# Where the casts and turns of the last activation tiles stand between two weight tiles of a quantised matmul with residual

### What does this kernel compute?

```python
lora_delta = lora_B @ lora_A * (32.0 / 64)
cb = codebook / jnp.clip(jnp.max(jnp.abs(codebook)), 1e-08)
scale = jnp.exp(scale_log)
wg = (weight + lora_delta).reshape(O, I // 128, 128)
normalized = wg / scale
idx = jnp.searchsorted((cb[:-1] + cb[1:]) * 0.5, normalized, side='left')
quantized = cb[idx]
w = stop_gradient(quantized - normalized) + normalized
return x + x @ ((w * scale).reshape(O, I) + lora_delta).T
```

### What does the change do?

The third low-rank term is computed half by half, around the subtraction of the second half of weight tile 0, where keep-warm matmuls stood; the keep-warm matmuls ahead of cell (0,2) are gone, and the wait for the bank with them, which the cell itself has. Weight tile 1 is turned after six instead of four slices of cell (0,2). ScalarE instead of GpSimd fills tile 1 with the lowest code. VectorE turns each of the activation tiles 5 to 11 one step earlier in its list. The casts of tiles 12 to 15 stand between the splits of weight tile 1. GpSimd normalises weight tile 2 and fills it after the low part of tile 12, not after those of 13 and 14; VectorE adds tile 2's low-rank term before the turn of tile 15 and before turning out cell (0,2).

```diff
@@ TensorE
-            def low_rank_first(j):
+            def low_rank_first(j, halves=(0, 1)):
...
-                last.then_inc(s_delta, 1)
+                if halves[-1] == 1:
+                    last.then_inc(s_delta, 1)
...
             cell_half(0, 0, 0)
-            keep_warm(1, 7)
+            keep_warm(1, 9)
             turn_weight(0, 1)
+            low_rank_first(2, (0,))
             subtract_wh(0, 1)
-            keep_warm(1, 4)
+            low_rank_first(2, (1,))
             cell_half(0, 0, 1)
             for h in range(2):
                 cell_half(0, 1, h)
-            low_rank_first(2)
-            pe.wait_ge(s_evac, 1)
-            keep_warm(0, 6)
-            cell_half(0, 2, 0)
+            cell_part(0, 2, range(0, 6))
             turn_weight(1, 0)
-            cell_part(0, 2, range(4, 6))
+            cell_part(0, 2, range(6, 7))
             subtract_wh(1, 0)
-            cell_part(0, 2, range(6, 8))
+            cell_part(0, 2, range(7, 8))
             turn_weight(1, 1)
@@ ScalarE
+            x_hi(4)
             w_hi(0, 0)
-            x_hi(4)
             w_low(0, 0)
-            for k in range(4, TH):
-                first_mask(1, k)
+            first_mask(1, 4)
             x_hi(5)
+            first_mask(1, 5)
+            first_mask(1, 6)
             x_hi(6)
+
+            act.wait_ge(s_s0, 2)
+            nc.scalar.copy(v[:, 1, :].rearrange("p (k a d) -> p k a d", k=KT, a=NA),
+                           scaled0[:, 1, :, :].unsqueeze(3).to_broadcast([P, KT, NA, Q])).then_inc(s_init1, 1)
+            x_hi(7)
             mask(1, 0)
-            mask(1, 1)
             w_hi(0, 1)
-            x_hi(7)
+            x_hi(8)
             w_low(0, 1)
-            for k in range(2, TH):
+            for k in range(1, TH):
                 mask(1, k)
-                if k < 6:
-                    x_hi(6 + k)
-            for h in range(2):
-                w_hi(1, h)
-                w_low(1, h)
-            for n in range(12, NX):
-                x_hi(n)
+                if k < 4:
+                    x_hi(8 + k)
+            w_hi(1, 0)
+            w_low(1, 0)
+            x_hi(12)
+            w_hi(1, 1)
+            x_hi(13)
+            w_low(1, 1)
+            x_hi(14)
+            x_hi(15)
@@ VectorE
                     add_low_rank(1, 1)
+                    x_turn(5)
                 if k in (3, 5):
-                    x_turn(5 if k == 3 else 6)
+                    x_turn(6 if k == 3 else 7)
             finish(0, 1)
-            x_turn(7)
+            x_turn(8)
             for k in range(TH):
                 for h in range(2):
                     pick(1, k, h)
-                if k < 4:
-                    x_turn(8 + k)
-                if k == 4:
+                if k < 3:
+                    x_turn(9 + k)
+                if k == 3:
                     evacuate(0, 0)
             for h in range(2):
                 finish(1, h)
             evacuate(0, 1)
-            for n in range(12, NX):
+            for n in range(12, 15):
                 x_turn(n)
-            evacuate(0, 2)
             for h in range(2):
                 add_low_rank(2, h)
+            x_turn(15)
+            evacuate(0, 2)
@@ GpSimd
-            for n in range(4):
+            for n in range(5):
                 x_lo(n)
-            begin(1)
-            x_lo(4)
             normalise(1)
-            for n in range(5, NX - 2):
+            for n in range(5, 13):
                 x_lo(n)
+            normalise(2)
             begin(2)
-            x_lo(NX - 2)
-            normalise(2)
-            x_lo(NX - 1)
+            for n in range(13, NX):
+                x_lo(n)
```

More of the change, by code:

```diff
@@ L130, in cond_residual_kernel @@
         s_xT, s_xh, s_xl = sem("x_transposed"), sem("xh_ready"), sem("xl_ready")
+        s_init1 = sem("second_codes_begun")
         s_minus, s_wd = sem("minus_identity_ready"), sem("wh_subtracted")
@@ L250, in _ @@
                     last.then_inc(s_bt, 1)
-            def low_rank_first(j):
+            def low_rank_first(j, halves=(0, 1)):
                 if j >= 2:
                     pe.wait_ge(s_sum, 2 * (j - 1))
-                for h in range(2):
+                for h in halves:
                     last = nc.tensor.matmul(acc[:, BANK_D + 2 * (j % 2) + h, :], bfull[:, j, :], aw[0:R, N * h:N * (h + 1)],
                                             start=True, stop=True)
-                last.then_inc(s_delta, 1)
+                if halves[-1] == 1:
+                    last.then_inc(s_delta, 1)
             def low_rank(j):
@@ L577, in pick @@
                 if k == 0 and h == 0:
-                    dve.wait_ge(s_init, j + 1)
+                    if j == 1:
+                        dve.wait_ge(s_init1, 1)
+                    else:
+                        dve.wait_ge(s_init, max(j, 1))
                 if k >= 1:
```

### What did one profiled run look like?

How to read it: one execution, slowest core, us unless ns; L and a number is a source line. 1 busy time by engine, 2 the same in 40 slices (tenths; PEclk the granted TensorE clock), 3 DMA queues, 4 the chain that set the end, 5 groups by cost and what they waited for, 6 DMA issues and landing times.

```text
span 235.9 us, 2630 instructions
## 1 busy us (share of the span) xinstructions
PE 209.4 (89%) x919; PEld 167.8 (71%) x919; DVE 146.8 (62%) x249; ACT 98.4 (42%) x110; POOL 66.9 (28%) x41
## 2 busy tenths in 40 slices
PE   0950788999937999999999999999999999999993
PEld 0510566678825888888888888888888888888893
DVE  0999999996009943866486648664866488421110
ACT  3679779804827304530453045304530453000000
POOL 1189888920999104000400040004000300000000
PEclk9999999999995999999999999999999999999999
DMA  5999999990004440730003438300044440001455
GB/s 125 223 232 225 226 228 227 230 208 3 0 0 89 92 89 0 178 90 0 3 8 81 97 83 178 89 0 3 4 86 95 86 89 0 0 0 36 100 108 114
DMA packets 47100, 21.96 MB, mean 93 GB/s; under 512 B 37744, under 2 KB 45936, under 8 KB 47088
## 3 DMA queue, kind: packets, MB, share of 16 engines
q1 hardware_dynamic: 44768, 21.51, 42.8%
q10 hardware_dynamic: 2320, 0.30, 0.8%
HBM read 13.41 MB, written 8.39 MB: 92 GB/s over the span
## 4 chain that ended last, share of the span: by engine, by line
PE 77%; DVE 9%; POOL 4%; issue 3%; ACT 3%; DMA 1%; ACTq 1%; DVEq 0%
PE acc L315 23%; PE acc L317 22%; PE acc L316 22%; DVE v L583 4%; POOL xl L724 3%; PE acc L286 3%; ACT masks L410 1%; DVE xt_whole L565 1%; DMA logs<-in_L_cond_scale_log_dram 1%; PE acc L275 1%; PE acc L269 1%; PE acc L268 1%; PE acc L334 1%; PE acc L333 1%; PE acc L332 1%
## 5 line engine op out<-in xcount | busy, mean ns | idle before, releaser
L315 PE MATMUL acc<-xh,wh 128*128 128x512 f32 x248 | 99.9, 403 | 6.0 <-DVE osb L612 5.3
L317 PE MATMUL acc<-xh,wl 128*128 128x512 f32 x248 | 98.4, 397 | 0.0
L316 PE MATMUL acc<-xl,wh 128*128 128x512 f32 x248 | 98.3, 396 | 0.0
L583 DVE COPY_PREDICATED v<-masks,acc 128x512 f32<-128x512 int32 x112 | 74.2, 726 | 14.0 <-ACT masks L410 12.9
L410 ACT ACTIVATE masks<-un,nthr 128x1024 f32<-128x1024 f32 x49 | 55.7, 1152 | 27.5 <-DVE v L583 21.3
L315 PEld LDWEIGHTS acc<-xh,wh 128*128 128x128 f32 x248 | 47.6, 192 | 16.9 <-DVE osb L612 5.7
L317 PEld LDWEIGHTS acc<-xh,wl 128*128 128x128 f32 x248 | 47.5, 192 | 10.3
L316 PEld LDWEIGHTS acc<-xl,wh 128*128 128x128 f32 x248 | 47.6, 192 | 9.5
L612 DVE STREAM_TRANSPOSE osb<-acc 128x512 f32<-128x512 f32 x31 | 22.2, 715 | 49.1 <-PE acc L317 49.1
L724 POOL TENSOR_TENSOR xl<-xt_whole,xh 128x1024 fp32r<-128x1024 f32 x16 | 38.0, 2394 | 13.0 <-ACT xh L393 13.0
L718 POOL TENSOR_TENSOR un<-un,rscale 128x1024 f32<-128x1024 f32 x7 | 13.3, 1901 | 93.5 <-DVE un L573 93.5
(11 more groups left out here) (68 smaller groups left out, 99.5 us busy)
## 6 DMA issues: line engine op xcount, KB each, us to landing
out_dram<-osb SPq DMA_DIRECT2D x60, 128.0 KB, 2.5
un<-in_L_cond_weight_dram SPq DMA_DIRECT2D x32, 128.0 KB, 3.6
xraw<-in_x_dram SPq DMA_DIRECT2D x24, 128.0 KB, 4.6
osb<-in_x_dram SPq DMA_DIRECT2D x24, 128.0 KB, 6.4
xh_landing<-in_x_dram SPq DMA_DIRECT2D x16, 128.0 KB, 7.8
a_whole<-in_L_cond_lora_A_dram SPq DMA_DIRECT2D x2, 256.0 KB, 4.8
v<-in_L_cond_lora_B_dram SPq DMA_DIRECT2D x4, 64.0 KB, 2.6
out_dram<-osb SPq DMA_DIRECT2D x4, 64.0 KB, 2.0
```

The source lines that it names most:

```text
L315: nc.tensor.matmul(acc[:, n % 2, :], wh[:, j % 2, k, :], xh[:, k, toks], start=k == 0, stop=False)
L316: nc.tensor.matmul(acc[:, n % 2, :], wh[:, j % 2, k, :], xl[:, k, toks], start=False, stop=False)
L317: last = nc.tensor.matmul(acc[:, n % 2, :], wl[:, j % 2, k, :], xh[:, k, toks], start=False, stop=k == KT - 1)
L583: nc.vector.copy_predicated(v_half(j, h), m.bitcast(I32), codes[:, k + 1, j, :, h].unsqueeze(2).unsqueeze(3) .to_broadcast([P, NA, KH, Q]) ...
```

### How fast was the old version?

| | before |
|---|---|
| median time | 238.44 us |
| the profiled execution's own time | 237.67 us |
| its span | 235.9 us |
| PE busy (share of the span) | 209.4 us (89%) |
| DVE busy | 146.8 us (62%) |
| ACT busy | 98.4 us (42%) |
| POOL busy | 66.9 us (28%) |
| cast of one activation tile, ACT | 1046 ns |
| turn of one activation tile, DVE | about 1.23 us |
| low part of one activation tile, POOL | 2394 ns |
| filling a weight tile with the lowest code, POOL | 1082 ns |

### Faster or slower?

Change in run time: -3.6%.

The changed kernel takes 230.03 us (median of 4 runs, 229.12 to 230.39) against 238.57 us (median of 4 runs, 237.86 to 238.93): a ratio of 0.964 with a 95% interval of 0.9603 to 0.9677. That is 8.5 us less. The profiled execution has 229.12 us and a span of 227.3 us, 8.6 us under the span of before.

A forecast was written before the change was run, and what follows sets the result against it. The prediction took TensorE to set the end, with almost no idle time behind the two places changed. Gains of 1.8 + 5.3 + 1.9 = 9.0 us gave 229.5 us, range 227.5 to 233.5.

The forecast's parts named there:

- The wait goes: 5.3 us: Ahead of cell (1,2): TensorE's 5.28 us wait for cell (1,0) to be turned out disappears, gaining 5.3 us.
- The chain that the prediction laid out: Ahead of cell (1,2): low part 12 ends near 57.2 us, normalisation near 59.1, mask, picks and turn-out near 64.3.
- The part that it gave to the casts: Ahead of cell (1,2): late casts left GpSimd idle 10.40 us, delaying normalisation; cast 12 between the splits brings it forward.
- The clock term: Behind the wait for cell (1,2): nine matmuls take 0.23 instead of 0.43 us, gaining 1.9 us.
- The first term: Ahead of cell (0,2): GpSimd loses a 1.04 us fill and casts come a step earlier, gaining about 1.8 us.
- The two dangers: VectorE delaying weight tile 1 (less gain), and the clock dropping after the unfilled wait ahead of cell (0,2) (240.5 us).
- VectorE's denser list: At weight tile 1: its finish moves from 49.8 to about 51.3 us, slack under 1 us, so less gain.
- The way to the other side: Unfilled wait ahead of cell (0,2) lowers the clock for two cells, giving 240.5 us; chance of slower overall 0.03.

### Why was the prediction right, with two of its reasons wrong?

The forecast was 229.5 us in a range of 227.5 to 233.5, from a sum of 1.8 + 5.3 + 1.9 = 9.0 us. Measured were 230.03 us and 8.5 us.

**Main cause of the outcome.** TensorE stood still for 5.3 us ahead of cell (1,2), the third cell of weight tile 1, because VectorE had placed the turn-out of cell (1,0) behind the first picks of weight tile 2, and these waited by way of a mask for GpSimd to normalise tile 2. GpSimd worked its list in order and had two low parts, a fill and a third low part ahead of that normalisation. With only the normalisation moved up to stand right behind the low part of tile 12, the kernel before fell from 238.81 to 231.99 us: 6.8 us of the 8.5. The step into cell (1,2) fell from 5.66 to 0.52 us.

**"The wait goes: 5.3 us" was right.** In the changed kernel cell (1,2) starts 0.23 us after the matmul before it. The chain that the prediction laid out came true link by link: low part 12 forecast to end near 57.2 us and measured 57.6, normalisation 59.1 and 59.4, turn-out 64.3 and 64.2.

**The part that it gave to the casts was wrong.** The prediction put the late normalisation down to late casts, for which GpSimd idled 10.4 us, and named as the remedy only the cast of tile 12 between the splits of weight tile 1, although its figures have the normalisation right behind the low part of tile 12. With GpSimd's early normalisation alone that idle time was still 10.42 us and the long wait was gone; with the casts alone put back behind the splits the changed kernel took 230.51 us, which the intervals don't tell from 230.03. The casts do mend the wait where the normalisation is late: the kernel with only the part ahead of cell (0,2) changed took 237.39 us, and the changed kernel with only the normalisation put back behind the fill and the low parts of tiles 13 and 14 took 233.24. So the two remedies overlap, and their gains must not be added: by the medians 4.2 us for the casts without the other (VectorE's late order, which differs between these two kernels, included), and 0.5 us, within the noise, with it.

**The clock term, 1.9 us, was right.** Before, nine matmuls behind the wait took 4.01 us (the step behind the first was 0.60, the other eight 0.43 each) in a stretch with a granted clock of 0.53, the lower level of 1.2 GHz; after, they ran 0.23 apart at 1.00, which is 2.0 us for nine. (Nine steps of 0.43 instead of 0.23, as the prediction had it, give 1.8 and not 1.9; the slower first step makes up for it.) From the start of cell (1,2) to the turn of tile 2 it was 13.81 us and is 11.79, 2.0 less. The Trainium skill, TensorE: Matmul & The Clock Gate, section What's actually happening, has the clock of the array at one of two levels set by how busy it has been; the stretches at 0.53 behind a wait and 1.00 without one agree. The same page, section Wait — 56ns, not 53.3ns?, puts 512-column matmuls 426.7 ns apart at the lower level and 215.7 ns at the higher; here the lower agrees with 0.43 us, and at the higher level the step measures 0.227 us, which is what counts.

**The first term, 1.8 us, was the right size for a wrong reason.** Cell (0,2) starts 1.74 us earlier in the two profiled executions. The prediction put this down to a 1.04 us fill taken from GpSimd and to casts one step earlier. With the fill given back to GpSimd the kernel took 229.35 us and the cell began at 47.56 instead of 47.43 us: the fill fits into time in which GpSimd waits for cast 4 (1.22 us in the changed kernel). The trace of before had this already, since GpSimd still idled 0.86 us for that cast behind the fill:

```profile
24.28 1.04 POOL L711 COPY v<-scaled 128x1024 f32<-128x1024 f32 x1
26.18 2.39 POOL L724 TENSOR_TENSOR xl<-xt_whole,xh 128x1024 fp32r<-128x1024 f32 x1 [0.86 <-ACT xh L393]
...
30.81 2.40 POOL L724 TENSOR_TENSOR xl<-xt_whole,xh 128x1024 fp32r<-128x1024 f32 x1 [0.38 <-ACT xh L393]
33.43 2.38 POOL L724 TENSOR_TENSOR xl<-xt_whole,xh 128x1024 fp32r<-128x1024 f32 x1 [0.22 <-ACT xh L393]
```

What is left of the reason are the earlier casts. Before, GpSimd waited 0.38, 0.22 and 1.13 us for them ahead of the low parts of tiles 5, 6 and 7, and the seven low parts from tile 5 to tile 11 went from 30.81 to 48.92 us; after, they went from 29.91 to 47.29, with waits of 0.18 and 0.25 us. That the casts do it is argued from these waits; no run moved them alone.

**A term was missing: 0.57 us lost.** The prediction had TensorE through cell (1,1) near 65.4 us; the last matmul of it began at 65.65 and the next cell at 65.88. Weight tile 1 is now turned after six slices of cell (0,2), and one slice is too short to cover each split by ScalarE: TensorE steps 0.41 and 0.48 us instead of 0.23 there, just behind the ends of the splits. With the part ahead of cell (0,2) changed alone, the same 0.6 us of the earlier start was lost, and that kernel took 237.39 us against 238.81. That the place of the turn does it is read from these rows; no run put it back alone. The trace adds up to 1.74 - 0.57 + 5.43 + 2.02 = 8.62 us, and without this loss it would be 9.2, slightly more than the forecast's 9.0.

**The two dangers did not come.** VectorE's denser list was feared to finish weight tile 1 at 51.3 us instead of 49.8; it did so at 51.0, and TensorE turned the tile at 51.60 without a wait. The way to the other side had the clock fall in the wait ahead of cell (0,2) once the keep-warm matmuls were gone. That wait is 0.89 us, and the matmuls of the two cells after it run 0.23 us apart but for the steps around the turns and splits of tile 1; the granted clock is 1.00 in every window read from 37.3 to 90 us.

### What carries over to other kernels?

An engine that is busy for 28% of the span can set the time of one that is busy for 89%: follow the wait of the bound engine back through each engine's list, and look in every list for work that stands ahead of the link but isn't needed by it. The Trainium skill, Perfetto Trace Analysis, section Optimization Strategy, has the reader find the gaps of the engine in question and then what must signal to end them; here one gap of 5.3 us of TensorE, with the slow matmuls behind it, held 7.4 of the 8.6 us that the trace shows won, and its end lay three engines back. When two edits act on the same wait, test them in all four combinations before crediting either: here the early casts and the early normalisation are worth about 4.2 and 6.9 us each without the other, and about 0.5 and 3.2 us with it. And before moving work off an engine, see whether it doesn't already fit into a wait of that engine.

### What was not expected of the hardware?

A wait of 2.3 us was followed by the lower clock, and late. In the profiled execution of the changed kernel with the normalisation of tile 2 put back behind the fill and the low parts of tiles 13 and 14, TensorE stood still for 2.3 us, ran six matmuls at the higher level (1.55 us from 68.52 to 70.07), and only then eight at the lower, 0.43 us apart, until 73.43; the windows have the granted clock at 0.93 and then 0.51. Before the change, behind a wait of 5.3 us, the slow matmuls came at once. So the cost of a wait can stand in rows that look unconnected with it: 8 × 0.2 = 1.6 us in this execution, an estimate from its steps, on top of the 2.3. It doesn't come each time. Of the four runs of that kernel, the profiled one and one more had a mean granted clock of 0.99 and took 233.52 and 233.84 us; the other two had 1.00 and took 232.97 and 232.59, some 0.9 us less. Why the clock fell in two and not in the others, these runs don't show.
